# Four transformer blocks in one kernel: weights packed by layer and turned ahead, two parting DMAs for four, another sequence of pieces

### What does this kernel compute?

```python
x = _L0(x, cond, ctx, ...)      # nx = ln(x); softmax(q k) v; router over 3 experts; x + gate * (routed @ out_w + out_b)
# L1, L2 (adaptive norms from silu(cond) @ W + b):
x = x + gate_sa * (softmax(q k^T * scale) v @ W_proj + b)
x = x + softmax(qc kc^T * scale) vc @ W_cproj + b
x = x + gate_ff * (gelu(modulated ln(x) @ fc1 + b) @ fc2 + b)
# L3: weights used as w.T, rotary turn of q and k, norms from cond @ ln_w.T + ln_b
qkv = adaln(x) @ qkv_w.T;  x = x + attn(rope(q), rope(k), v) @ sa_out_w.T
x = x + attn(rope(xn @ q_w.T), rope(ctx @ k_w.T), ctx @ v_w.T) @ ca_out_w.T
x = x + gelu(xn @ ffn_w1.T + b1) @ ffn_w2.T + b2
```

### What was edited?

All weights are laid out by the host code ahead of the launch: one array a layer, the matrices of layer 3 and block 0 already turned, the vectors as columns. The setup loads them in few DMAs from two queues, in the order of use, and waits on semaphores of their own. Layers 1 to 3, the first x, ctx and masks are waited for by the first five visits where they are first used. The sign of the rotary turn moves from the weights into the table of sines. GpSimd clears `km` and `pd` in place of VectorE. The parting of an attention takes two DMAs of twice the size instead of four. All numbers of PLACES and SPOTS are others; the pieces are the same.

```diff
-    "part1s": "188 273 347 572 813 1147 1416 1678 1939 2212 2470 2739 2984 3257 3516 3776 ...",
+    "part1s": "207 265 357 573 798 1141 1410 1691 1932 2193 2475 2736 2984 3266 3515 3788 ...",
...
-    k[:, K_SIN:K_SIN + S] = np.sin(ang)
+    k[:, K_SIN:K_SIN + S] = np.where(p % 32 < 32 // 2, -1, 1)[:, None] * np.sin(ang)
...
+        from_sp = [(fold[:, 0:n_turned, :], io["turned"]), (w0e1[:], io["experts"]), (w0g1[:], io["gate"])]
+        from_act = [(condT, io["condT"]), (cols[:], io["columns"]), (konst[:], io["consts"]), (w0r[:], io["router"]),
+                    (w0o[:], io["L0_xcond_out_w"]), (w0g2[:], io["L0_xcond_gate_w2"]),
+                    (rbias[:], io["L0_xcond_router_b"].rearrange("(o e) -> o e", o=1).broadcast_to((128, NE)))]
...
             @block.sync
             def _(sp):
-                    for dst, src in straight:
-                        sp.dma_start(dst, src).then_inc(loaded, 16)
-                    for G in groups:
-                        sp.dma_start(G.x[:], token_rows(x_rows, G.n)).then_inc(first_in, 16)
-                        sp.dma_start(G.ctx[:], token_rows(c_rows, G.n)).then_inc(first_in, 16)
-                        for b2 in range(2):
-                            sp.dma_start(*mask_rows(G, b2)).then_inc(first_in, 16)
-                sp.wait_ge(loaded, 16 * (n_sp + n_act))
-                sp.wait_ge(first_in, 64 * NS)
+                for dst, src in from_sp:
+                    sp.dma_start(dst, src).then_inc(loaded, 16)
+                sp.dma_start(mods, io["mods"]).then_inc(mods_in, 16)
+                sp.dma_start(projs[:], io["projs"]).then_inc(projs_in, 16)
+                for G in groups:
+                    sp.dma_start(G.x[:], token_rows(x_rows, G.n)).then_inc(x_in, 16)
+                    sp.dma_start(G.ctx[:], token_rows(c_rows, G.n)).then_inc(ctx_in, 16)
+                for L in layers:
+                    sp.dma_start(layers[L][:], io[f"layer{L}"]).then_inc(layer_in[L], 16)
...
             @block.tensor
             def _(pe):
-                pe.wait_ge(loaded, 16 * (n_sp + n_act))
-                for n, (w, i) in enumerate(blocks):
-                    if n >= 4:
-                        pe.wait_ge(*done("turned", n - 4))
-                    pe.transpose(bank[n % 4][:, 0:D], stage[:, n, :], ident).then_inc(*tick("pe", ("turn", n)))
+                pe.wait_ge(loaded, 16 * n_loads)
+                for n, (m, w, rhs, _, _) in enumerate(tables):
+                    if n == from_mods:
+                        pe.wait_ge(mods_in, 16)
+                        pe.wait_ge(*done("silu cond"))
+                    if n >= 4:
+                        pe.wait_ge(*done("table", n - 4))
+                    pe.matmul(bank[n % 4][0:w.shape[-1], 0:B], w, rhs, start=True, stop=True).then_inc(*tick("pe", ("table product", n)))
                     if n < len(folds):
                         pe_fold(pe, n)
...
+            @block.gpsimd
+            def _(pool):
+                for G in groups:
+                    pool.memset(G.km[:], 0.0)
+                    pool.memset(G.pd[:], 0.0).then_inc(*tick("pool", ("keys cleared", G.n)))
...
             sp.wait_ge(*done("mixed", G.n, tag))
             for s in range(2):
-                for odd in range(2):
-                    sp.dma_start(G.parted[odd:128:2, s, :], G.mixed[s:128:2, odd, :]).then_inc(parted[G.stream], 16)
+                sp.dma_start(G.parted[:, s, :], G.mixed[s:128:2, :, :]).then_inc(parted[G.stream], 16)
...
+        def layer_loaded(pe, G, L):
+            if G.n < NS:
+                pe.wait_ge(layer_in[L], 16)
```

More of the change, by code:

```diff
@@ L523, in build @@
         route_tok = sb("route_tok", [128, NG * TT, 4])
-        w0q, w0k, w0v = sb("w0q", [128, D]), sb("w0k", [128, D]), sb("w0v", [128, D])
+        w0k = sb("w0k", [128, D])
         w0r = sb("w0r", [128, 3, 4])
@@ L528, in build @@
         w0g1, w0g2, w0o = sb("w0g1", [128, 3, D]), sb("w0g2", [128, D]), sb("w0o", [128, D])
-        w1 = {n: sb("w1" + n, [128, k, D]) for n, k in (("qkv", 3), ("proj", 1), ("q", 1), ("kv", 2), ("cproj", 1), ("fc1", 4), ("fc2", 4))}
-        w2 = {n: sb("w2" + n, [128, k, D]) for n, k in (("qkv", 3), ("proj", 1), ("q", 1), ("kv", 2), ("cproj", 1), ("fc1", 4), ("fc2", 4))}
-        w3 = {n: sb("w3" + n, [128, k, D]) for n, k in (("qkv", 3), ("proj", 1), ("q", 1), ("kv", 2), ("cproj", 1), ("fc1", 4), ("fc2", 4), ("rot", 4))}
+        projs = sb("projs", [128, len(_PROJS), D])
+        layers = {L: sb(f"layer{L}", [128, sum(n for _, n in blocks), D]) for L, blocks in _LAYERS.items()}
+        weights = {}
+        for L, blocks in _LAYERS.items():
+            at = 0
+            weights[L] = {}
+            for name, n in blocks:
+                weights[L][name] = layers[L][:, at:at + n, :]
+                at += n
+        for i, (L, name) in enumerate(_PROJS):
+            weights[L][name] = projs[:, i:i + 1, :]
+        w1, w2, w3 = (weights[L] for L in (1, 2, 3))
         table = sb("table", [128, NM, B])
@@ L578, in build @@
         G0, G1 = groups[0:2]
-        spare = G1.wide[:].rearrange("p c t -> p (c t)").rearrange("p (c n) -> p c n", n=D)
-        for i, w in enumerate((w1, w2, w3)):
-            w["mod"] = spare[:, 6 * i:6 * i + 6, :]
+        mods = G1.wide[:].rearrange("p c t -> p (c t)").rearrange("p (c n) -> p c n", n=D)[:, 0:18, :]
         ident = konst[:, K_ID:K_ID + 128]
@@ L608, in build @@
         sems = {"pe": pe_done, "act": act_done, "dve": dve_done, "pool": pool_done}
-        loaded = sem("weights_loaded")
-        first_in = sem("first_group_loaded")
+        loaded, mods_in, projs_in = sem("first_weights_loaded"), sem("modulations_loaded"), sem("projections_loaded")
+        layer_in = {L: sem(f"layer_{L}_loaded") for L in (1, 2, 3)}
+        x_in, ctx_in, masks_in = sem("first_x_loaded"), sem("first_ctx_loaded"), sem("first_masks_loaded")
         route_out, route_in = sem("route_table_written"), sem("route_table_spread")
@@ L623, in token_rows @@
             return rows[n * T:(n + 1) * T, :].rearrange("(t p) d -> p t d", p=128)
[L625 to L629, removed]
-            return cols[:, a:a + n], v.rearrange("(n p) -> p n", p=128)
-        def chunks_in(t, name, rows=1):
-            v = io[name]
-            dst = t[:, :, :] if len(t.shape) == 3 else t[:, :]
-            if rows > 1:
-                return dst, v.rearrange("(c p) n -> p c n", p=128)
-            return dst, v.rearrange("p (c n) -> p c n", n=128) if len(t.shape) == 3 else v
@@ L639, in build @@
-        straight = [
-            (konst[:], io["consts"]),
-            (visits[NS].x[:, 0, :], io["cond_1024"]),
-            chunks_in(w0q, "L0_xcond_Wq"), chunks_in(w0k, "L0_xcond_Wk"), chunks_in(w0v, "L0_xcond_Wv"),
-            (w0e1[:, 0], io["L0_xcond_e_w1"][0].rearrange("(c p) r -> p c r", p=128)),
-            (w0e1[:, 1], io["L0_xcond_e_w1"][1].rearrange("(c p) r -> p c r", p=128)),
-            (w0e1[:, 2], io["L0_xcond_e_w1"][2].rearrange("(c p) r -> p c r", p=128)),
-            (w0e2[:].rearrange("p e c n -> p (e c) n"), io["L0_xcond_e_w2"].rearrange("e (c p) h -> p (e c) h", p=128)),
-            (w0g1[:], io["L0_xcond_gate_w1"].rearrange("(c p) h -> p c h", p=128)),
-            chunks_in(w0g2, "L0_xcond_gate_w2"), chunks_in(w0o, "L0_xcond_out_w"),
-            (w0r[:, :, 0:3], io["L0_xcond_router_W"].rearrange("(c p) e -> p c e", p=128)),
-            (rbias[:], io["L0_xcond_router_b"].rearrange("(o e) -> o e", o=1).broadcast_to((128, NE))),
-            chunks_in(w1["mod"], "L1_xcond_ada_w"), chunks_in(w1["qkv"], "L1_xcond_qkv_w"),
-            chunks_in(w1["proj"], "L1_xcond_sa_proj_w"), chunks_in(w1["q"], "L1_xcond_q_w"),
-            chunks_in(w1["kv"], "L1_xcond_kv_w"), chunks_in(w1["cproj"], "L1_xcond_ca_proj_w"),
-            chunks_in(w1["fc1"], "L1_xcond_fc1_w"), chunks_in(w1["fc2"], "L1_xcond_fc2_w", 4),
-            chunks_in(w2["mod"], "L2_xcond_W_mod"), chunks_in(w2["qkv"], "L2_xcond_W_qkv"),
-            chunks_in(w2["proj"], "L2_xcond_W_proj"), chunks_in(w2["q"], "L2_xcond_W_qc"),
-            chunks_in(w2["kv"], "L2_xcond_W_kvc"), chunks_in(w2["cproj"], "L2_xcond_W_cproj"),
-            chunks_in(w2["fc1"], "L2_xcond_W_mlp1"), chunks_in(w2["fc2"], "L2_xcond_W_mlp2", 4),
-        ]
@@ L661, in build @@
-        turned = [("L3_xcond_ln1_w", "mod", 0, 2), ("L3_xcond_ln2_w", "mod", 2, 2), ("L3_xcond_ln3_w", "mod", 4, 2),
[3 rows of a table removed]
-        blocks = [(w, i) for _, w, a, n in turned for i in range(a, a + n)]
-        stage = G0.wide[:].rearrange("p c t -> p (c t)")[:, 0:len(blocks) * D].rearrange("p (c n) -> p c n", n=D)
-        at = 0
-        for name, w, a, n in turned:
-            v = io[name]
-            src = v.rearrange("p (c n) -> p c n", n=D) if w == "fc2" else v.rearrange("(c p) n -> p c n", p=128)
-            straight.append((stage[:, at:at + n, :], src))
-            at += n
@@ L678, in mask_rows @@
```

(175 more changed lines are left out.)

### What does the profiler show before the change?

The page is one execution under the profiler, slowest core; times in us unless marked ns, Lnnn a source line. Parts: engine busy times, 40 slices in busy tenths (PEclk is TensorE's granted clock), DMA queues, the critical chain, the costliest instruction groups (busy, mean ns, idle before and its releaser), DMA issues.

```text
span 2489.9 us, 78678 instructions
## 1 busy us (share of the span) xinstructions
PE 2203.7 (89%) x31388; PEld 1764.1 (71%) x31388; DVE 2006.2 (81%) x4538; ACT 2004.5 (81%) x4426; POOL 683.6 (27%) x804
## 2 busy tenths in 40 slices
PE   4988898999999989999998999988989999998876
PEld 3765777777777767777776777777777777776654
DVE  5777888888888888888788888887888888888754
ACT  2887888888888878888788888887888888887864
POOL 1123322223222223322232322322322322322211
PEclk9999999999999999999999999999999999999987
DMA  5110111111111111111111111110111111110100
GB/s 132 35 40 29 42 40 39 47 34 34 49 36 42 38 41 36 34 44 42 35 45 35 45 46 34 38 42 28 44 45 36 40 42 38 33 41 28 36 27 22
DMA packets 138852, 100.62 MB, mean 40 GB/s; under 512 B 39616, under 2 KB 133760, under 8 KB 138496
## 3 DMA queue, kind: packets, MB, share of 16 engines
q1 hardware_dynamic: 129984, 95.55, 12.1%
q10 hardware_dynamic: 8512, 0.03, 0.2%
HBM read 28.29 MB, written 4.29 MB: 13 GB/s over the span
## 4 chain that ended last, share of the span: by engine, by line
PE 48%; ACT 27%; DMA 7%; DVE 7%; SPq 4%; issue 4%; POOL 1%; DVEq 0%; ACTq 0%; POOLq 0%
PE psum L879 10%; PE psum L921 7%; PE psum L856 7%; PE psum L906 6%; DMA wide<-wide 5%; PE psum L937 5%; ACT xn L1019 4%; SPq L1063 4%; ACT wide L1047 3%; ACT wide L1472 3%; PE psum L951 2%; PE psum L1010 2%; ACT L956 2%; ACT L1472 2%; ACT wide L1055 2%
## 5 line engine op out<-in xcount | busy, mean ns | idle before, releaser
L1103 POOL TENSOR_SCALAR km<-kT,konst 128x256 f32<-128x256 f32 x384 | 355.2, 936 | 1078.4 <-DVE kT L1083 457.2
L1047 ACT ACTIVATE wide<-psum 128x1024 f32<-128x1024 f32 x384 | 386.5, 1017 | 53.4 <-PE psum L921 51.3
L1127 DVE TENSOR_REDUCE mx<-psum 128x16 f32<-128x1024 f32 x320 | 389.1, 1216 | 47.4 <-PE psum L906 45.6
L921 PE MATMUL psum<-konst,wide 128*128 128x128 f32 x3072 | 406.1, 277 | 17.6 <-DVE wide L1129 15.3
L1129 DVE TENSOR_TENSOR wide<-psum,mx 128x1024 f32<-128x1024 f32 x320 | 391.7, 1224 | 11.0
L921 PEld LDWEIGHTS psum<-konst,wide 128*128 128x128 f32 x3072 | 351.9, 142 | 57.8 <-DVE wide L1129 26.5
L1001 POOL TENSOR_SCALAR wide<-x,mv,rstd 128x128 f32<-128x128 f32 x256 | 207.0, 815 | 587.5 <-ACT rstd L984 587.4
L1019 ACT ACTIVATE xn<-psum,table 128x64 f32<-128x64 f32 x896 | 287.0, 406 | 44.1 <-PE psum L1010 42.4
L906 PE MATMUL psum<-km,qT 32*64 32x256 f32 x6144 | 218.6, 391 | 54.9 <-DMA km<-kT 18.0
L937 PE MATMUL psum<-wide,vb 128*32 128x64 f32 x12288 | 213.6, 221 | 23.1 <-ACT wide L1047 14.0
L937 PEld LDWEIGHTS psum<-wide,vb 128*32 128x32 f32 x12288 | 183.5, 110 | 69.4 <-issue 18.6
(11 more groups left out here) (223 smaller groups left out, 4537.6 us busy)
## 6 DMA issues: line engine op xcount, KB each, us to landing
wide<-wide SPq DMA_DIRECT2D x768, 64.0 KB, 1.9
wide<-probs_by_expert SPq DMA_DIRECT2D x32, 384.0 KB, 3.6
km<-kT SPq DMA_DIRECT2D x384, 32.0 KB, 1.8
x<-in_x_dram SPq DMA_DIRECT2D x32, 128.0 KB, 2.5
ctx<-in_ctx_dram SPq DMA_DIRECT2D x32, 128.0 KB, 2.3
out_dram<-x SPq DMA_DIRECT2D x32, 128.0 KB, 2.0
w0e<-in_L_xcond_e_w_dram SPq DMA_DIRECT2D x4, 384.0 KB, 5.6
mask<-in_mask_BxS_bf_dram SPq DMA_DIRECT2D x64, 8.0 KB, 3.3
```

The source lines that it names most:

```text
L921: ins = pe.transpose(b[:, p, t:t + 128], G.ss[:, 2 * c + rr, a:a + 128], ident)
L1047: act.activation(G.pT[:, c].rearrange("k p h q -> k p (h q)"), two_banks(name), ACT.Exp, scale=SCALE)\
L1103: pool.tensor_scalar(G.km[:, j, :], G.kT[:], konst[:, K_OWN + j:K_OWN + j + 1], None, ALU.mult)\
L1127: dve.tensor_reduce(top, heads(s), AX_X, ALU.max).then_inc(*tick("dve", ("max", G.n, tag, c)))
```

### How long did it take before?

| | |
|---|---|
| median of 3 runs | 2492.49 us (2483.46 to 2496.09) |
| the profiled execution, its own time | 2491.69 us |
| its span in the trace | 2489.9 us, 78678 instructions |
| TensorE busy | 2203.7 us (89%), 31388 matmuls |
| VectorE busy | 2006.2 us (81%) |
| ScalarE busy | 2004.5 us (81%), 135 table loads of 1283 ns |
| GpSimd busy | 683.6 us (27%) |
| mean granted TensorE clock | 0.985 |
| DMA | 138852 packets, 100.62 MB |

### What happened to the run time?

Change in run time: -4.6%.

| | before | after |
|---|---|---|
| median | 2494.29 us (4 runs) | 2378.35 us (4 runs, 2376.41 to 2381.11) |
| ratio | | 0.9544, 95% interval 0.9514 to 0.9574 |
| span of the profiled execution | 2489.9 us | 2376.4 us |
| mean granted TensorE clock | 0.985 | 0.990 |

The stretches of the trace after, in the columns of the earlier trace rows: until TensorE's first instruction, rest of the setup, first visits, visits, end.

The account below looks back on a forecast made before the run. The prediction took the setup's weight loads and, in the visits, TensorE (busy 1951 of 2150 us) as bounds: 2492 - 25 (setup) - 20 (visits) - 2 (drain) = 2445 us, between 2405 and 2480.

Parts of the forecast that it names:

- the sum for the visits: Visits, 150 to 2300 us: at most 199 us to win; 20 us counted for the shorter parting with the new sequence.
- lies close beside it: Visits: a chain through TensorE, 48% already, lies close beside the chain of waits that halved issues shorten by about 50 us.
- The cut to 20 us: Visits: halving the issues takes about 50 us from the chain; with the sequence fitted to the shorter parting, 20 us counted.
- The rival of the forecast: Visits: new sequence raises TensorE's idle share from 9% to 11%, 43 us; about 2515 us; chance of slower 0.04.
- The setup: Before the visits: gated on about 2.2 MB, some 10 us at 229 GB/s; visits start near 25 us; gain 25 us.
- the layers are in before they are asked for: First visits: the layers, 3.1 MB more, are in by 35 us, before the first visits ask for them.
- The drain: After 2300 us, where TensorE works 143 of 190 us: gives perhaps 2 us.

### Why the forecast had the direction right and the size wrong

The change made the kernel 116 us faster (ratio 0.9544); 47 us were forecast, and 87 at most. The main cause is the parting of the attentions in two DMAs in place of four. Put alone into the kernel before, it gave 91.5 us (0.9628, 0.9603 to 0.9654).

**The step that failed is the sum for the visits.** The forecast read that each parting loses two issues, 1.2 us, that the chain would lose about 50 us by it, and then cut this to 20 us for parting and sequence together, since a chain through TensorE "lies close beside it". Measured for the two together: 95.0 us, the drain included. Two things were wrong in it.

- *The cut to 20 us.* Shortening only the time until a parting can be used, with SyncE's queue kept as busy as before by two idle copies, gave 53.0 us; giving ScalarE its sums first, out of four DMAs, gave 58.4 us. So the 50 us read off the chain were about the size of this part and should not have been cut; that they agree so well may be luck, since the chain is one path of many. The trace of before had the reason: ScalarE works in order and stood still 124.6 us for partings, 89 times. A wait of 1.4 us on average, shortened by 1.2 us, is nearly gone, and the engine that stands still holds back what the other four streams want of it. With two DMAs it waited 47.2 us, 33 times. That TensorE had 48% of the chain does not mean that it is a second limit beside it: it was idle 186 of 2050 us in the visits (150 to 2200 us), and in the same 2050 us it now gets through 28312 matmuls instead of 27125.
- *A term that was missing.* SyncE issues a DMA in about 0.6 us and takes the next one after it. The copies of the keys, which the score products wait for, stand right behind 95 of the 192 partings. Four issues held them for 2.4 us, two hold them for 1.2 us. The idle time of TensorE ahead of the score products was 54.9 us before, 27.3 us with two partings, and 55.1 and 55.9 us in the two kernels that shortened the parting but left four issues in the queue. Those two kernels lack 38 and 33 us of the 91.5, each give or take some 9 us by the intervals. So much is the freed queue worth. The 28 us of idle time ahead of the score products point to the key copies; how much falls to the other DMAs of the queue was not tried. The key copies still took 1.8 us from issue to landing. The Trainium skill ("DMA: Bandwidth & Descriptors", Issuing engines are not separate DMA queues) calls the time that a sequencer takes to initiate a DMA "usually small relative to the DMA itself". Here it isn't: 0.6 us against 1.8 to 2.1 us to landing, and four in a row are longer than the transfer.

A part of the gain came with a higher clock, which the forecast does not have. For the same 31388 matmuls TensorE was busy 2203.7 us before and 2181.3 us with the two partings alone, at a mean granted clock of 0.985 and 0.991. What the clock adds to the time by itself no run shows.

**The new sequence** adds little: 41.5 us alone, but 3.5 us once the parting is short (0.9610 for both, 0.9628 for the parting alone, with overlapping intervals). Alone it lowers ScalarE's waits for partings from 124.6 to 79.9 us; the two DMAs alone lower them to 47.2 us, and both together to 28.3 us. How the sequence does it with no more ScalarE work between the two ends of a parting was not tried and stays open. The rival of the forecast, a sequence that leaves TensorE idle more often, didn't come about.

**The setup** was taken for 25 us and gave less. Alone it gave 11.6 us (0.9956, 0.9934 to 0.9978); in the whole change, the ratio of 0.9544 against 0.9610 without it makes about 16 us, give or take 10. The visits start at 31.15 us where 25 were estimated, before near 50. Three terms were mis-sized. The loads that gate the first product were in at 13.93 us, not at 10: the forecast counted 2.2 MB at 229 GB/s, but by then the engines had moved 305 GB/s x 13.93 us = 4.2 MB, loads for later among them, and the last that the product waited for was the small router bias, issued at 4.11 us as the last of ScalarE's loads. ScalarE issued the ten masks one after the other at the end of its setup work, until 29.85 us, and the visits began 2.7 us after TensorE's last setup product. And they began at half the clock, as told below. That the layers are in before they are asked for was right: after the start no wait for a layer's DMA is on TensorE's list.

**The drain** was taken for 2 us and gave some 10. The last 1885 matmuls took 189.9 us before, at a granted clock of 0.86, and 180.1 us with the two partings alone, at 0.91. These 10 us are a part of the 91.5.

### What carries over to other kernels?

Read a wait in an engine that works in order, and is shared by several streams, as lost time for most of its length: here 53.0 us were gained where ScalarE's waits fell by 73.7, and 58.4 where they fell by 83.7. Don't discount it because another engine has the larger share of the chain; what an engine that is busy most of the time can still give is its idle time in the stretch. And when DMAs leave one queue, count its issues: each holds up everything behind it, so look for what stands right behind the pieces that change, and for who waits for it. Two gains that end the same wait don't add (91.5 and 41.5 us alone, 95.0 together); time them together before either is credited to the sum.

### What did the runs show of the hardware?

- Shape of a transfer: the same bytes in two DMAs instead of four took 0.6 us of SyncE's queue for each DMA in both cases (median 600 ns at 128 KB, 597 ns at 64 KB), so half the queue time, and 2.1 us instead of 1.9 to landing.
- Shape of the loads: with the 53 separate issues of the kernel before the DMA engines, busy all the time, moved 229 GB/s; with the packed arrays, again at full share, they moved 326 GB/s from 10 to 20 us of the kernel after:

```profile
10.00:20.00 10.00, 6.06 (x27) 5.59 (x27) 2.42 (x10) 1.98 (x6) 0.00 (x0) 1.00 1.01 326
```

- With the setup moved forward the visits began at half of TensorE's clock. In the kernel after, TensorE worked from 13.93 us on, stood still from 28.4 to 31.15 us at the barrier, and the granted clock was then:

```profile
25.00:28.50 3.50, 2.99 (x24) 2.71 (x23) 2.14 (x12) 0.00 (x0) 0.00 (x0) 1.00 0.20 42
28.50:31.10 2.60, 0.00 (x0) 0.00 (x0) 0.52 (x1) 0.00 (x0) 0.00 (x0) 0.64 0.16 22
31.10:35.00 3.90, 3.81 (x14) 3.31 (x15) 3.74 (x23) 3.73 (x11) 1.65 (x3) 0.50 0.04 9
35.00:40.00 5.00, 4.12 (x32) 2.76 (x32) 2.33 (x10) 3.97 (x15) 4.70 (x7) 0.89 0.00 2
```

It fell to the lower level, 1.2 GHz, in the idle stretch and stayed there for the first 3.9 us of the visits. In the trace of before, where TensorE stood still for 1.5 us at the same barrier, the granted clock was 1.00 across it:

```profile
40.00:50.00 10.00, 8.46 (x69) 8.27 (x69) 8.80 (x42) 0.52 (x3) 0.00 (x0) 1.00 0.12 16
50.00:55.00 5.00, 4.06 (x25) 2.70 (x25) 3.67 (x24) 4.76 (x16) 3.00 (x4) 1.00 0.00 2
```

At half the clock for 3.9 us, and at 0.89 for the next 5, some 2.5 us of TensorE's work are lost, by these rows (3.9 x 0.5 + 5 x 0.11). That is an estimate. That it was the longer standstill that lowered the clock is not shown: no run of the new setup kept the clock up across the barrier.
